# Routed expert up projections as three products of high and low parts, with the low parts fetched per tile

**Profile.** One profiled execution on the slowest core, in us unless ns is written; L12 is line 12 of the kernel. 1 busy time (PEld: TensorE's weight loads), 2 busy tenths in 40 slices (PEclk: granted clock), 3 DMA queues, 4 the chain that ended last, 5 costly groups with the idle time before them and its releaser, 6 DMA issues.

```text
span 1226.8 us, 26659 instructions
## 1 busy us (share of the span) xinstructions
PE 1195.9 (97%) x9948; PEld 1051.6 (86%) x9948; DVE 840.0 (68%) x1691; ACT 601.5 (49%) x1353; POOL 499.0 (41%) x489
## 2 busy tenths in 40 slices
PE   7999999999989999999899999999999999999997
PEld 6788888888778777777689999999999999999996
DVE  5657777777775343343578788887876767777686
ACT  4344444444334555555455454554545545565443
POOL 3022433443354000000276777667764444444442
PEclk8999999999999999999999999999999999999999
DMA  8555534653576233333311012010110100000001
GB/s 259 204 167 178 194 98 147 211 198 99 188 295 256 84 105 103 108 104 104 114 30 61 27 31 65 27 61 27 32 55 1 36 1 1 1 2 1 1 27 44
DMA packets 66717, 114.93 MB, mean 94 GB/s; under 512 B 7968, under 2 KB 36512, under 8 KB 65440
## 3 DMA queue, kind: packets, MB, share of 16 engines
q1 hardware_dynamic: 60448, 96.45, 23.5%
q0 software_dynamic: 6144, 16.79, 4.3%
HBM read 48.85 MB, written 60.16 MB: 89 GB/s over the span
## 4 chain that ended last, share of the span: by engine, by line
PE 89%; issue 3%; DVE 3%; POOL 2%; ACT 1%; DMA 1%; SPq 0%; POOLq 0%; DVEq 0%; ACTq 0%
PE bank L852 8%; PE six L869 6%; PE bank L931 5%; PE bank L929 5%; PE bank L930 5%; PE six L970 5%; PE bank L472 3%; PE bank L473 3%; PE bank L474 3%; PE bank L1007 2%; PE bank L1005 2%; PE bank L1006 2%; PE bank L942 2%; PE bank L941 2%; PE bank L943 2%
## 5 line engine op out<-in xcount | busy, mean ns | idle before, releaser
L1854 DVE TENSOR_TENSOR sq<-xs 128x512 f32<-128x512 f32 x128 | 131.0, 1024 | 39.3 <-ACT xs L1351 39.3
L2076 POOL TENSOR_TENSOR rstd<-msq,half_pow 128x8 f32<-128x8 f32 x64 | 106.0, 1657 | 95.8 <-DVE msq L1861 93.9
L1332 ACT ACTIVATE pT<-six,rstd 128x256 f32<-128x256 f32 x128 | 60.8, 475 | 169.0 <-PE six L971 169.0
L2088 POOL TENSOR_TENSOR pT<-pT,tri_mul 128x512 f32<-128x512 f32 x64 | 82.0, 1281 | 142.6 <-ACT pT L1380 142.6
L852 PE MATMUL bank<-experts,xT 128*128 x316 | 109.7, 470 | 0.8 <-ACT xT L1276 0.8
L929 PE MATMUL bank<-bw_h,xT1h 128*128 128x512 f32 x256 | 105.6, 412 | 0.8 <-ACT v L1356 0.8
L2001 POOL TENSOR_TENSOR hid_l<-hid,hid_h 128x256 fp32r<-128x256 f32 x64 | 50.3, 786 | 137.2 <-ACT hid_h L1107 137.1
L1420 DVE TENSOR_TENSOR yT1l<-six,yT1h 128x512 fp32r<-128x512 f32 x64 | 44.3, 692 | 84.6 <-ACT yT1h L1385 84.6
L931 PE MATMUL bank<-bw_l,xT1h 128*128 128x512 f32 x256 | 100.3, 392 | 0.0
L930 PE MATMUL bank<-bw_h,xT1l 128*128 128x512 f32 x256 | 99.9, 390 | 0.0
L2079 POOL TENSOR_TENSOR qn<-xs,rstd 128x256 f32<-128x256 f32 x128 | 91.5, 737 | 5.0
(11 more groups left out here) (324 smaller groups left out, 3818.4 us busy)
## 6 DMA issues: line engine op xcount, KB each, us to landing
cells_scratch<-zeros SPq DMA_DIRECT2D x8, 4352.0 KB
xg<-cells_scratch SPq DMA_DIRECT2D x79, 128.0 KB, 2.1
cells_scratch<-y SPq DMA_DIRECT2D x79, 128.0 KB, 1.7
experts<-pack_experts_dram SPq DMA_DIRECT2D x16, 608.0 KB, 10.7
raw<-pack_attn_dram SPq DMA_DIRECT2D x8, 1024.0 KB, 5.0
qkA<-qkc SPq DMA_DIRECT2D x64, 64.0 KB, 2.3
w_full<-pack_w_dram SPq DMA_DIRECT2D x4, 512.0 KB, 7.2
out_dram<-x_all SPq DMA_DIRECT2D x8, 256.0 KB, 2.2
```

Source lines behind the costliest of these rows:

```text
L1854: dve.tensor_tensor(out=sq[:, tt, :], in0=x_qk, in1=x_qk, op=ALU.mult).then_inc(sq_sb, 1)
L2076: pool.tensor_tensor(out=rstd[:, r, :], in0=msq[:, r, :], in1=half_pow[:], op=ALU.pow).then_inc(rstd_sb, 1)
```

**Starting point.**

| | before |
|---|---|
| time, median of 3 | 1227.82 us |
| the profiled execution | 1228.6 us, span 1226.8 us |
| busy share of TensorE, VectorE, ScalarE, GpSimd | 97%, 68%, 49%, 41% |
| chain that ended last | TensorE 89%, VectorE 3%, issue 3%, GpSimd 2% |
| up projection, L852 | 316 matmuls, 109.7 us busy |
| first start of L852 and last | 397.3 us and 595.7 us |
| row fetch, L423, and row store, L429 | 79 of 128 KB each, landing after 2.1 us and 1.7 us |
| granted TensorE clock | 0.995 of full speed |
| DMA, 50 to 330 us | 41 to 62% busy |
| DMA, 397 to 597 us | 31 to 32% busy, 98 to 99 GB/s |

**Reference program.**

```python
xn = layernorm(x)
s = attention1(xn, wq, wk, wv, wo, ...)          # 16 heads of 128
scores = sigmoid(einsum('ed,btd->bte', gate_w, xn)) + gate_b
weights, indices = top_k(scores, 4)
weights = weights / weights.sum(-1)
shared = silu(xn @ w1_shared) * (xn @ w3_shared) @ w2_shared
h1, h2 = xn @ w1_routed[e], xn @ w3_routed[e]    # 256 -> 176 each
routed = sum over the 4 experts e of weight * (silu(h1 * h2) @ w2_routed[e])
x = x + s * silu(shared + routed)
```

**Change tried.** The routed up projection becomes three float32r products for each half of the contraction: high rows by high weights, low rows by high weights, high rows by low weights. High and low parts of all 16 experts' up weights are made in the first attention (three experts in a batch, one in the last), the high ones by a copy on ScalarE, the low ones by a subtraction on GpSimd, and stored in DRAM. The high parts are loaded for all experts before the routed stage. The low part of one expert, 352 KB, is fetched for each tile into one of three buffers. Rows are transposed two tiles ahead instead of one, and VectorE makes their low part. The group of row buffers shrinks from 8 to 4. The order of SyncE's queue in the routed stage is now store, fetch of rows, fetch of low weights.

```diff
-EW = KD * 2 * HE + 2 * D
+UW = KD * 2 * HE
+EW = UW + 2 * D
...
-GROUP = 8
+GROUP = 4
...
+UNIT0 = NTILE - 7
+STAGED = (3, 3, 3, 3, 3, 1)
...
-        experts = sc("experts", [P, NE, EW])
+        xTl = region(XT_END, LATE)("xTl", [P, 2, KD, P], F32R)
+        ex_up, ex_dn = sc("ex_up", [P, NE, UW], F32R), sc("ex_dn", [P, NE, 2 * D])
...
-        xT = sc("xT", [P, 2, KD, P])
+        xTh = sc("xTh", [P, 2, KD, P], F32R)
+        up_l = sc("up_l", [P, 3, UW], F32R)
...
+            def load_up(r):
+                e = staged(r)
+                sp.dma_start(stage_full[:, 0:len(e), :], pack_experts[e[0]:e[-1] + 1, :, 0:UW].rearrange("e p n -> p e n"))\
+                  .then_inc(stage_loaded, 16)
+            def store_up(r):
+                e = staged(r)
+                sp.wait_ge(up_made, parts_made(r + 1))
+                for s, part in enumerate((stage_h, stage_l)):
+                    sp.dma_start(up_dram[s, e[0]:e[-1] + 1].rearrange("e p n -> p e n"),
+                                 part[:, 0:len(e), :].bitcast(F32)).then_inc(up_stored, 16)
+                sp.wait_ge(up_stored, 32 * (r + 1))
+            load_up(0)
...
             for b in range(1, last):
                 spread(b + 1, 0)
+                store_up(b - 1)
+                if b < len(STAGED):
+                    load_up(b)
+                else:
+                    sp.dma_start(raw[:, 1, :], pack_attn[0]).then_inc(raw_loaded[1], 16)
                 store_norm(b - 1)
...
-            for e in range(5):
-                load_expert(e)
+            load_up_h(0, 9)
...
-            for e in range(5, 10):
-                load_expert(e)
+            load_up_h(9, NE)
             sp.wait_ge(yT0_ps, NB)
             sp.wait_ge(down_ps, NJ * NB)
-            for e in range(10, NE):
-                load_expert(e)
+            for first in (0, 8):
+                load_down(first, first + 8)
...
+            def load_up_l(i):
+                after(sp, up2_ps, NS + i - 2 if i >= 3 else 0)
+                sp.dma_start(up_l[:, i % 3, :].bitcast(F32), up_dram[1, bass.ds(expert_of(i), 1)].rearrange("a p n -> p (a n)"))\
+                  .then_inc(up_loaded[i % 3], 16)
             sp.wait_ge(tables_made, 1)
+            packed = nc.values_load_multi_w_load_instructions(
+                tile_pack[0:1, :], engines=[mybir.EngineType.SP], min_val=0, max_val=NE ** PACK - 1,
+                skip_runtime_bounds_check_because="four numbers of experts, each under sixteen, as base-16 digits")[1]
+            def expert_of(i):
+                return (packed[i // PACK] >> (4 * (i % PACK))) & (NE - 1)
             c = cells(0, GROUP)
             for sent in cells_sent:
                 sp.wait_ge(sent, 16 * TT * TOPK * NB // 2)
             for j in range(GROUP):
                 load_rows(j, j, c[j])
-            for g in range(1, NG1):
-                count = min(GROUP, NTILE - GROUP * g)
-                c = cells(GROUP * (g - 1), GROUP + count)
-                for j in range(GROUP):
-                    if j < count:
-                        load_rows(GROUP * g + j, j, c[GROUP + j])
-                    store_rows(GROUP * (g - 1) + j, j, c[j])
-            for j in range(count):
-                store_rows(GROUP * g + j, j, c[GROUP + j])
+                if j < 3:
+                    load_up_l(j)
+            for g in range(1, NG1 + 2):
+                first = max(0, GROUP * (g - 2))
+                c = cells(first, min(NTILE, GROUP * (g + 1)) - first)
+                for i in range(GROUP * g, GROUP * (g + 1)):
+                    if 0 <= i - 6 < NTILE:
+                        store_rows(i - 6, (i - 6) % GROUP, c[i - 6 - first])
+                    if i < NTILE:
+                        load_rows(i, i % GROUP, c[i - first])
+                    if 3 <= i - 2 < NTILE:
+                        load_up_l(i - 2)
...
-                after(pe, xT_sb, i - 1)
+                after(pe, xTl_sb, i - 1)
...
             def expert_up(m, i, j, e):
                 pe.wait_ge(u2_sb, m - 1)
-                pe.wait_ge(xT_sb, i + 1)
+                pe.wait_ge(xTl_sb, i + 1)
+                pe.wait_ge(up_loaded[i % 3], 16 * (i // 3 + 1))
+                o, r = banks[j % 2][:, 0:2 * HE], j % 2
                 for k in range(KD):
-                    last = pe.matmul(banks[j % 2][:, 0:2 * HE], xT[:, j % 2, k, :], weights(e, k * 2 * HE, 2 * HE),
-                                     start=k == 0, stop=k == KD - 1)
+                    c = slice(k * 2 * HE, (k + 1) * 2 * HE)
+                    pe.matmul(o, xTh[:, r, k, :], weights(ex_up, e, k * 2 * HE, 2 * HE), start=k == 0, stop=False)
+                    pe.matmul(o, xTl[:, r, k, :], weights(ex_up, e, k * 2 * HE, 2 * HE), start=False, stop=False)
+                    last = pe.matmul(o, xTh[:, r, k, :], up_l[:, i % 3, c], start=False, stop=k == KD - 1)
                 last.then_inc(up2_ps, 1)
...
+            rows_T(1, 1)
             pe.wait_ge(slot_sb, NB + 1)
-            pe.wait_ge(experts_loaded, 16 * NE)
+            pe.wait_ge(experts_loaded, 16 * N_EXPERT)
             for i in range(NTILE):
                 j, m = i % GROUP, NS + i
                 expert_up(m, i, j, expert_of(i))
-                if i < NTILE - 1:
-                    rows_T(i + 1, (j + 1) % GROUP)
+                if i < NTILE - 2:
+                    rows_T(i + 2, (j + 2) % GROUP)
                 expert_down(m - 2, m % 2, expert_of(i - 2) if i >= 2 else None)
...
+            def up_hi(r):
+                n = len(staged(r))
+                act.wait_ge(stage_loaded, 16 * (N_W2 + r + 1))
+                act.activation(stage_h[:, 0:n, :], stage_full[:, 0:n, :], ACT.Copy).then_inc(up_made, 1)
...
+                if b <= len(STAGED):
+                    up_hi(b - 1)
...
+            def rows_lo(i, r):
+                dve.wait_ge(xT_sb, i + 1)
+                lo(xTl[:, r, :, :].rearrange("p k t -> p (k t)"), six[:, r, 0:KD * P],
+                   xTh[:, r, :, :].rearrange("p k t -> p (k t)")).then_inc(xTl_sb, 1)
...
+            rows_lo(0, 0)
+            rows_lo(1, 1)
             for i in range(NTILE):
                 m = NS + i
                 expert_hidden(m, m % 2)
+                if i < NTILE - 2:
+                    rows_lo(i + 2, i % 2)
                 hidden_T(m - 1, (m - 1) % 2)
...
+            def up_lo(r, parts):
+                if r < len(STAGED):
+                    pool.wait_ge(up_made, parts_made(r) + 1)
+                    for n in parts:
+                        if n < STAGED[r]:
+                            pool.tensor_tensor(out=stage_l[:, n, :], in0=stage_full[:, n, :],
+                                               in1=stage_h[:, n, :].bitcast(F32), op=ALU.subtract).then_inc(up_made, 1)
...
+                    up_lo(b - 1, (0, 1))
                 hidden_lo(b, 0)
+                if not first:
+                    up_lo(b - 1, (2,))
```

More of the change, by code:

```diff
@@ L52 @@
 ROUTE = 18
-UNIT0 = GROUP * (NG1 - 1)
+UNIT0 = NTILE - 7
+STAGED = (3, 3, 3, 3, 3, 1)
 LN_EPS, RMS_EPS = 1e-5, 1e-6
@@ L111, in build @@
         w3_h, w3_l = sa("w3_h", [P, KD, FF], F32R), sa("w3_l", [P, KD, FF], F32R)
+        stage_full = region(XT_END, LATE)("stage_full", [P, 3, UW])
+        stage_l = region(XT_END, LATE)("stage_l", [P, 3, UW], F32R)
+        stage_h = region(LOW - 3 * UW * 4, LOW)("stage_h", [P, 3, UW], F32R)
         wqk_full = region(LOW + 4096, LATE)("wqk_full", [P, KD, 4 * P])
@@ L207, in build @@
         rows_dram = cells_dram.rearrange("c p d -> (c p) d")
+        up_dram = nc.dram_tensor("up_scratch", [2, NE, P, UW], F32).ap()
         xT1_dram = nc.dram_tensor("xT1_scratch", [2, NB, P, KD * T], F32).ap()
@@ L212, in build @@
             "x0_loaded", "x_loaded", "later_loaded", "consts_loaded"))
-        ident_loaded, qk_loaded, vo_loaded, w2_loaded = (sem(n) for n in (
-            "ident_loaded", "qk_loaded", "vo_loaded", "w2_loaded"))
+        ident_loaded, qk_loaded, vo_loaded, stage_loaded = (sem(n) for n in (
+            "ident_loaded", "qk_loaded", "vo_loaded", "stage_loaded"))
         ffn_loaded = [sem("ffn_half0_loaded"), sem("ffn_half1_loaded")]
@@ L256, in build @@
         TABLE_STEPS = 12
+        up_made, up_stored, xTl_sb = sem("up_made"), sem("up_stored"), sem("xTl_sb")
+        up_loaded = [sem(f"up_loaded{n}") for n in range(3)]
         xg_loaded = [sem(f"xg_loaded{j}") for j in range(GROUP)]
@@ L264, in build, with staged, parts_made @@
             "g1_sb", "thg_sb", "gate_sb", "so_sb", "o_sb_made"))
-        N_CONST, N_W2, N_X, N_LATER, N_POW = 2, 2, 4, 6, 5
+        N_CONST, N_W2, N_X, N_LATER, N_POW, N_EXPERT = 2, 2, 4, 6, 5, 4
+        def staged(r):
+            return range(sum(STAGED[:r]), sum(STAGED[:r + 1]))
+        def parts_made(r):
+            return r + sum(STAGED[:r])
         def after(eng, s, value):
@@ L326, in _ @@
             sp.dma_start(kA.rearrange("p g t -> p (g t)"), k_rows_c).then_inc(consts_loaded, 16)
```

(47 more changed lines are left out.)

**After the run.** New time over old: 1.1049, so slower.

The changed kernel takes 1357.04 us (median of 9 runs, 1348.23 to 1364.16) against 1227.93 us before (10 runs, 1225.42 to 1229.55). The ratio is 1.1049, 95% interval 1.1015 to 1.1083: slower by 129 us. The profiled execution took 1360.47 us, with a span of 1358.7 us against 1226.8 us.

A forecast was written before the change was run, and what follows sets the result against it. The prediction took the low-weight fetch behind the store in SyncE's queue to set the routed stage's pace: 1228 + 75 for that chain + 3 for staging in the first attention = 1306 us, range 1262 to 1330.

The forecast's parts named there:

- TensorE's own work falls to about 2.3 us a tile: Routed stage: three float32r products shorten the up projection, taking a tile from 2.55 to about 2.3 us, 20 us in all.
- The argument that the rows, fetched for a tile two turns ahead, come in time: Routed stage: rows fetched two tiles ahead arrive before TensorE needs them; no time was added for them.
- The fetch waits for a store, so two turns last as long as one chain: Routed stage, SyncE's queue: low weights issued behind a store make two turns take 7.0 us, one 3.5; 75 us over 79 tiles.
- From the store to the use 4.05 us: Routed stage: after the store at 2.95 us, two issue steps of 0.54 us and 3.0 us landing, ending at 7.0 us.
- The staging in the first attention, 3 us: First attention: extra copies, subtractions and some 17 MB of DMA delay operands of a saturated TensorE, adding 3 us.
- The other side: Routed stage: low weights land within their issuing turn, TensorE sets 2.3 us a tile, kernel about 1211 us; faster given 0.11.

**Why the forecast was right in direction and mechanism, and too small.**

The kernel got 129 us slower where 78 were forecast: 1357.04 us against 1306, with an upper bound of 1330. The main cause is the place in SyncE's queue of the fetch of the low weights, the low parts of one expert's up weights, 352 KB for each tile. It stands behind the store of a tile whose result TensorE makes only two turns before the weights are needed (a turn is TensorE's work for one tile of the routed stage). With the fetches of low weights and rows put ahead of the store, and nothing else changed, the kernel took 1249.92 us: 107 of the 129 us were gone, with the same bytes moved at 220 instead of 144 GB/s.

The step that failed is the length of the chain from the store to the first use of the low weights, put at 4.05 us and measured at 4.88; and TensorE's lower clock was not in the forecast at all: with the clock held at full the kernel took 14 us less.

- **TensorE's own work falls to about 2.3 us a tile: right.** A turn with its weights at hand takes 2.27 us, and before it took 2.55. Without the fetch, though, the kernel took 1222.43 us, 2.45 us a tile, because rows came late. The argument that the rows, fetched for a tile two turns ahead, come in time held in the slow kernel, where TensorE waited 0.6 us for them in all. At the new products' own pace it failed: rows also stand behind a store, they land 5.6 us after a turn began and are needed 5.6 us after it, and without the fetch TensorE lost 13.4 us to rows that landed later than most.
- **The fetch waits for a store, so two turns last as long as one chain: right.** In the timeline the store goes out 2.95 us after the turn began, as forecast, and the first use is two turns on. SyncE waited 184.7 us, in 70 places, for results to store, and 1.0 us, once, for a buffer of the low weights. So it was the store, and not a buffer, that held the fetch back. The Trainium skill, "DMA: Bandwidth & Descriptors", section "Anatomy of one DMA — SWDGE (gpsimd) path", says that a DMA engine waits for no semaphore: every wait is made by the sequencer that issues, before it hands the transfer on. The trace agrees: the 184.7 us stand in SyncE's own queue, and everything behind the store is issued after them.
- **From the store to the use 4.05 us: mis-sized.** The forecast had two steps of 0.54 us and 3.0 us for landing, taken between 256 KB in 2.7 us and 512 KB in 4.2 us. Measured were 0.54, 0.69 and 3.65 us to the first product that uses them. Of the 0.83 us that were missing, 0.15 are the third issue, which has register operations of its own to find its expert. Another 0.3 are the landing, 3.3 us in the median; a straight line between the forecast's own two transfers gives 3.26. The other 0.35 lie between landing and first product and had no term. The chain is 2.95 + 0.54 + 0.69 + 3.65 = 7.83 us, 3.92 us a turn instead of 3.5. This is the term that broke the range: 0.42 x 79 = 33 us take 1306 to 1339. With half of the low weights fetched the landing was 2.5 us and the kernel took 1318.41 us. The same page and section fit a transfer that GpSimd issues as 2.0 us plus its bytes at 436 GB/s; an estimate from it for 352 KB is 2.8 us, under the 3.3 measured here for transfers that SyncE issues.
- **The clock: not in the forecast.** TensorE had been busy without a gap in the routed stage, and its clock 1.00. Now it stood idle ahead of the up projection in 57 of the 79 turns, up to 4 us at a time, and the granted clock averaged 0.90: it dropped for spells to 1.2 GHz, where four down products take 1.91 instead of 1.03 us. Those lie inside the chain, ahead of the store: in one such turn the store went out after 3.90 instead of 2.95 us. With 1.1 us of useless products in front of each wait the clock stayed at 1.00, a tile took 3.95 instead of 4.21 us, and the kernel took 1342.75 us, 14 us less; what the useless products themselves cost was not separated. The Trainium skill, "TensorE: Matmul & The Clock Gate", section "HAM oscillation — how this bites in real kernels", describes products that start slow after waits for DMA, every time round a loop. The trace agrees in part: the waits come in most turns, but slow products only in some, and in the turn that began at 486.17 us, after a wait of 1.87 us, the up projection still ran at full clock and only what followed was slow.
- **The staging in the first attention, 3 us: right in size.** The routed stage began 1.8 us later. From 90 to 290 us TensorE was busy 39.94 of every 40 us, before and after, though from 130 to 250 us the DMA share rose from 0.50 to 0.70 and GpSimd's work from 17 to 22 us in each 40.
- **The other side, 1211 us if the weights landed within the turn of their issue: not met even with the order turned round.** With the fetches ahead of the store the kernel took 1249.92 us. TensorE still waited 27.4 us for low weights, 16.6 of them ahead of the one tile in four whose fetch is issued behind a reading of cell numbers, and 8.2 ahead of the next tile, whose fetch followed 1.7 us behind and landed after 4.35 us in the median.

What the runs give for the 132 us between the two traces: 3.92 - 2.54 = 1.38 us a tile from the chain at full clock, 109 us; 2 us ahead of the stage; and about 21 us, the rest, most of which is the clock: with it held at full a tile took 4.21 - 3.95 = 0.26 us less.

**What to carry to other kernels.**

On a queue that issues in order, a fetch inherits every wait ahead of it: count in turns from the latest result that it stands behind to its first use, and put fetches ahead of stores. Do so for every fetch of the queue: the rows stood behind the same store and were hidden only by the slower low weights. The cost of a chain over two turns is half its length per turn, so write down every link of it, register operations and the time from landing to first use too. When a saturated TensorE gets idle gaps, allow for its clock as well.

**What the runs showed that was not expected.**

- Adding work made a kernel faster: 395 products of 128x128 of no use, put where TensorE would stand idle, brought it from 1357 to 1343 us, with the granted clock of the stage at 1.00 instead of 0.90.
- The landing of one and the same transfer is not one number: 352 KB took 3.3 us in the median at 144 GB/s and 3.7 us at 220 GB/s, single ones up to 6.4 us. In the faster kernel a fetch issued 1.7 us behind another took 4.35 us in the median, and one issued 4.0 us behind another 3.05.
- Reading cell numbers into registers for the next tiles holds SyncE for about a microsecond: 1.61 us between two issues instead of 0.6 to 0.7, every four tiles. It was hidden in the changed kernel, where SyncE waited for results anyway, and showed when the fetches were put ahead of the store.
